# A gated recurrence whose keys come from SBUF, with two tanh calls a step

## The diff under test

Keys are stored in rows of 33 columns and read back by DMA replicated over 32 partitions for each head, as the queries are; GpSimd puts the value into column 33 (`place`). TensorE no longer takes part in the loop, and beta is no longer inverted. One tanh covers two of the four groups, without a scale. GpSimd multiplies the state by beta (`decay`, two groups a call) into `kept`, which `argument` adds. Keys and queries are projected ahead of values and betas, and stored with 16 DMAs where 64 were. Loads run two iterations ahead over four buffers where they ran one ahead over two. The removed lines stand in the kernel above.

```diff
+        keys_n = prep([P, POS, P // RN, GR, RN + 1])
+        queries_n = prep([P, POS, P // RN, GR, RN])
+        ksq = prep([P, POS // 2, P // RN, GR, RN])
+        knorm = prep([P, POS // 2 * B * RH])
+        nt_r = prep([P, 3, POS // 2 * B * RH])
+        keys = loop([P, STAGES, UNROLL, GR, RN + 1])
+        queries = loop([P, STAGES, UNROLL, GR, RN])
         SQ_0 = LAG
         sq = loop([P, SQ_0 + T, GR])
         hist = loop([P, UNROLL, GR, RN + 1])
         spent = loop([P, GR, RN + 1])
         nd = loop([P, GR])
         arg = loop([P, GR, RN])
...
+        kept = loop([P, GR, RN])
...
+        k_dram = nc.dram_tensor("k_dram", [P // RN, T, GR, RN + 1], F32, kind="Internal").ap()
+        q_dram = nc.dram_tensor("q_dram", [P // RN, T, GR, RN], F32, kind="Internal").ap()
...
+                sp.wait_ge(keys_zeroed, 1)
+                for ps in range(POS):
+                    at = slice(ps * P, (ps + 1) * P)
+                    sp.wait_ge(piece_out, PIECE[3] + (ps + 1) * B)
+                    sp.dma_start(q_dram[:, at].rearrange("h t g j -> t h (g j)"),
+                                 queries_n[:, ps].rearrange("t h g j -> t h (g j)")).then_inc(kq_stored, 16)
+                    if ps % (POS // 2) == POS // 2 - 1:
+                        half = ps // (POS // 2)
+                        sp.wait_ge(kn_ready, half + 1)
+                        for pk in range(half * (POS // 2), (half + 1) * (POS // 2)):
+                            at = slice(pk * P, (pk + 1) * P)
+                            sp.dma_start(k_dram[:, at].rearrange("h t g j -> t h (g j)"),
+                                         keys_n[:, pk].rearrange("t h g j -> t h (g j)")).then_inc(kq_stored, 16)
+                k_rows, q_rows = k_dram.rearrange("h t g j -> h (t g j)"), q_dram.rearrange("h t g j -> h (t g j)")
                 def load(it):
...
                     for h in range(P // RN):
...
+                        n = UNROLL * GR * (RN + 1)
+                        sp.dma_start(keys[h * RN:(h + 1) * RN, bass.ds(it % STAGES, 1)].rearrange("p o t g j -> p (o t g j)"),
+                                     k_rows[h, bass.ds((it % R_ITERS) * n, n)].partition_broadcast(RN)).then_inc(in_k, 16)
+                    for h in range(P // RN):
+                        n = UNROLL * GR * RN
+                        sp.dma_start(queries[h * RN:(h + 1) * RN, bass.ds(it % STAGES, 1)].rearrange("p o t g j -> p (o t g j)"),
+                                     q_rows[h, bass.ds((it % R_ITERS) * n, n)].partition_broadcast(RN)).then_inc(in_q, 16)
+                sp.wait_ge(kq_stored, 16 * STORES)
+                sp.wait_ge(piece_out, PIECE[6])
                 load(0)
+                sp.wait_ge(in_k, 64)
+                sp.wait_ge(in_q, 64)
+                load(1)
                 with sp.Fori(0, R_ITERS) as it:
...
+                    sp.wait_ge(arg_ready, it * (DUOS * UNROLL) + START)
                     sp.wait_ge(qp_ready, it * UNROLL + (START + LAG))
...
+                    sp.wait_ge(in_k, it * 64 + 128)
+                    sp.wait_ge(in_q, it * 64 + 128)
+                    load(it + AHEAD_R)
...
+                pool.wait_ge(piece_out, PIECE[2])
+                pool.memset(keys_n[:, :, :, :, RN:RN + 1], 0.0).then_inc(keys_zeroed, 1)
+                pool.wait_ge(kq_stored, 16 * STORES)
+                pool.wait_ge(piece_out, PIECE[6])
+                pool.memset(beta[:, T:T + 1, :], 0.0)
+                pool.memset(kept[:, :, :], 0.0).then_inc(decayed, DUOS)
                 pool.memset(hist[:, :, :, 0:RN], 0.0).then_inc(state, 1)
                 pool.memset(hist[:, :, :, RN:RN + 1], 1.0).then_inc(state, 1)
                 for s in range(LAG):
                     pool.memset(qprod[:, UNROLL - LAG + s, :, :], 0.0).then_inc(qp_ready, 1)
...
+                def place(it):
+                    pool.wait_ge(in_k, it * 64 + 64)
+                    pool.tensor_copy(keys[:, bass.ds(it % STAGES, 1), :, :, RN].squeeze(1),
+                                     v_neg[:, bass.ds((it % R_ITERS) * UNROLL, UNROLL), :]).then_inc(v_placed, 1)
+                def decay(it, s, d):
+                    at = slice(2 * d, 2 * d + 2)
+                    pool.wait_ge(state, it * (DUOS * UNROLL) + (DUOS * s + d + 1 + DUOS + S_0))
+                    rate = beta[:, bass.ds(it * UNROLL + s + 1, 1), at].squeeze(1).unsqueeze(2).broadcast_to([P, 2, RN])
+                    pool.tensor_tensor(kept[:, at, :], hist[:, s, at, 0:RN], rate, ALU.mult).then_inc(decayed, 1)
+                def query(it, s):
+                    if s == 0:
+                        pool.wait_ge(in_q, it * 64 + 64)
+                    if s % PAIR == 0:
+                        pool.wait_ge(sq_ready, it * PAIRS_N + (s // PAIR + 1 - (UNROLL - LAG) // PAIR + 1))
+                    pool.tensor_tensor(qprod[:, s, :, :], hist[:, s, :, 0:RN],
+                                       queries[:, bass.ds(it % STAGES, 1), s, :, :].squeeze(1),
+                                       ALU.mult).then_inc(qp_ready, 1)
+                place(0)
                 with pool.Fori(0, R_ITERS) as it:
                     for s in range(UNROLL):
...
+                        decay(it, s, 0)
+                        if s:
+                            query(it, s - 1)
+                        else:
+                            place(it + 1)
+                        decay(it, s, 1)
+                    query(it, UNROLL - 1)
...
+                kq_w = w_t[:, 1:5, :].rearrange("p (a g) (h n) -> p a h g n", a=2, n=RN)
+                for n in range(N_PIECES[3]):
+                    piece(PIECE[3] + n, lambda bank: [pe.matmul(
+                        bank[:, a * RH * RN:(a + 1) * RH * RN].rearrange("p (h g n) -> p h g n", h=P // RN, n=RN),
+                        xpT[:, n * P:(n + 1) * P], kq_w[:, a], start=True, stop=True) for a in range(2)][-1])
+                for j, first in ((4, 5), (5, 7)):
                     for n in range(N_PIECES[j]):
                         g, c = n // (SLOTS // 4), n % (SLOTS // 4)
                         piece(PIECE[j] + n, lambda bank: pe.matmul(
                             bank[:, :], w_t[:, first + g, :], xpT[:, c * BANK:(c + 1) * BANK], start=True, stop=True))
...
+                for n in range(N_PIECES[3]):
+                    bank = piece(PIECE[3] + n)[:, :].rearrange("p (a h g j) -> p a h g j", a=2, h=P // RN, j=RN)
+                    at = slice(n % B * RG, (n % B + 1) * RG)
+                    copy(keys_n[:, n // B, :, at, 0:RN], bank[:, 0])
+                    copy(queries_n[:, n // B, :, at, :], bank[:, 1]).then_inc(piece_out, 1)
+                for j, dst in ((4, v_neg), (5, beta)):
                     for n in range(N_PIECES[j]):
                         g, c = n // (SLOTS // 4), n % (SLOTS // 4)
                         bank = piece(PIECE[j] + n)[:, :].rearrange("p (s b t) -> p s b t", b=B, t=P)
                         d = dst[:, c * (BANK // B):(c + 1) * (BANK // B), g::RG].rearrange("p (s t) b -> p s b t", t=P)
...
+                        if j == 4:
                             ins = copy(d, bank, -1.0)
                         else:
                             ins = act.activation(d, bank, ACT.Sigmoid, bias=beta_bias[:, g:g + 1])
                         ins.then_inc(piece_out, 1)
...
                 act.wait_ge(state, 2)
                 with act.Fori(0, R_ITERS) as it:
                     for s in range(UNROLL):
                         if s % BLOCK == 0:
                             act.wait_ge(qp_ready, it * UNROLL + (s + START))
...
+                        for d in range(DUOS):
+                            at = slice(2 * d, 2 * d + 2)
+                            act.wait_ge(arg_ready, it * (DUOS * UNROLL) + (DUOS * s + d + 1 + START))
+                            act.activation(hist[:, s, at, 0:RN], arg[:, at, :], ACT.Tanh).then_inc(state, 1)
...
+                def key(it, s, g, n):
+                    return keys[:, bass.ds(it % STAGES, 1), s, g, 0:n].squeeze(1)
+                def delta(it, s, g):
+                    dv.scalar_tensor_tensor(out=spent[:, g, :], in0=hist[:, (s - 1) % UNROLL, g, :], scalar=-1.0,
+                                            in1=key(it, s, g, RN + 1), op0=ALU.mult, op1=ALU.mult,
+                                            accum_out=nd[:, g:g + 1]).then_inc(rdve, 1)
+                def argument(it, s, g, at):
                     dv.wait_ge(rdve, at)
...
+                    return dv.scalar_tensor_tensor(out=arg[:, g, :], in0=key(it, s, g, RN), scalar=nd[:, g:g + 1],
+                                                   in1=kept[:, g, :], op0=ALU.mult, op1=ALU.add)
                 def query_sum(rows, s):
...
                                      AX_X, ALU.add).then_inc(sq_ready, 1)
                 dv.wait_ge(state, 2)
...
+                dv.sem_inc(state, DUOS)
                 per = GR
                 with dv.Fori(0, R_ITERS) as it:
+                    dv.wait_ge(v_placed, it + 1)
```

(116 more changed lines are left out.)

34 lines of the change are left out of this document (removed).

## The computation

```python
xp = silu(einsum('btd,ed->bte', x, W_in))
k_all, v_all, q_all = proj(W_k), proj(W_v), proj(W_q)
beta_all = sigmoid(proj(W_beta) + b_beta)
S0 = zeros((b, h, n, n))

def step(S, inp):
    k, v, q, beta = inp
    kn = k / (norm(k, axis=-1, keepdims=True) + 1e-06)
    retrieved = einsum('bhij,bhj->bhi', S, kn)
    delta = v - retrieved
    S = tanh(beta[..., None] * S + delta[..., None] * kn[..., None, :])
    Sq = einsum('bhij,bhj->bhi', S, q)
    return S, Sq * silu(Sq)

_, outs = scan(step, S0, (k_all, v_all, q_all, beta_all))
y = einsum('btm,dm->btd', cell_out, W_out)   # cell_out: outs, heads side by side
```

## Where the time went without the edit

| | |
|---|---|
| median of 3 runs | 5833.05 us (5832.51 to 5833.62) |
| the profiled execution | 5831.88 us, span 5829.7 us |
| VectorE busy over the span | 4731.5 us (81%) |
| ScalarE busy | 3927.0 us (67%) |
| TensorE busy | 4430.7 us (76%) |
| GpSimd busy | 2501.0 us (43%) |
| VectorE's share of the chain that ended last | 25% |

### Profiler output for the unedited kernel

The page is one execution under the profiler, slowest core; times in us unless marked ns, Lnnn a source line. Parts: engine busy times, 40 slices in busy tenths (PEclk is TensorE's granted clock), DMA queues, the critical chain, the costliest instruction groups (busy, mean ns, idle before and its releaser), DMA issues.

```text
span 5829.7 us, 199881 instructions
## 1 busy us (share of the span) xinstructions
PE 4430.7 (76%) x63995; PEld 3021.8 (52%) x63995; DVE 4731.5 (81%) x18292; ACT 3927.0 (67%) x8278; POOL 2501.0 (43%) x3041
## 2 busy tenths in 40 slices
PE   6888888888888845555555555578888888888888
PEld 4656656565656623333333333346566665656565
DVE  6878777787778749999999999877777777777777
ACT  4656656665656637888888888656666666666666
POOL 4545545454445503333333333245454454545453
PEclk9999999999999975555555555599999999999999
DMA  3222222222222211111111111122222222222222
GB/s 86 55 69 51 57 63 57 64 56 64 56 66 55 57 34 46 45 45 45 47 46 45 45 45 45 32 62 57 63 57 64 56 56 65 57 63 57 63 57 51
DMA packets 245464, 320.43 MB, mean 55 GB/s; under 512 B 101018, under 2 KB 124400, under 8 KB 243572
## 3 DMA queue, kind: packets, MB, share of 16 engines
q1 hardware_dynamic: 245364, 318.96, 21.3%
HBM read 107.68 MB, written 5.24 MB: 19 GB/s over the span
## 4 chain that ended last, share of the span: by engine, by line
DVE 25%; PE 21%; issue 8%; ACT 4%; DVEq 2%; POOL 1%; SPq 1%; DMA 0%; POOLq 0%; ACTq 0%
DVE arena L1108 14%; PE rings L532 6%; DVE arena L1115 4%; PE psX L594 4%; PE psM L611 3%; PE rings L543 2%; DVE arena L989 2%; PE psM L637 2%; PE psX L563 2%; DVE arena L964 1%; ACT kT L757 1%; PE psM L646 1%; DVE arena L990 1%; ACT arena L757 1%; POOL arena L484 1%
## 5 line engine op out<-in xcount | busy, mean ns | idle before, releaser
L881 ACT ACTIVATE arena<-arena 128x32 f32<-128x32 f32 x4096 | 1318.6, 322 | 263.2 <-DVE arena L1115 242.5
L422 POOL TENSOR_TENSOR arena<-arena 128x512 f32<-128x512 f32 x792 | 993.5, 1276 | 825.6 <-DVE arena L964 825.6
L964 DVE TENSOR_TENSOR arena<-rings,rope_tab 128x512 f32<-128x512 f32 x1600 | 990.9, 680 | 393.5 <-ACT arena L778 393.3
L532 PE MATMUL rings<-wqkv,arena 128*128 (+1 forms) x2400 | 1166.9, 616 | 15.5 <-ACT xres L757 7.2
L430 POOL TENSOR_TENSOR arena<-arena 128x1024 f32<-128x1024 f32 x392 | 737.2, 1902 | 498.8 <-DVE arena L937 498.8
L778 ACT ACTIVATE arena<-rings 128x512 f32<-128x512 f32 x800 | 478.2, 598 | 410.2 <-PE rings L532 400.5
L484 POOL TENSOR_TENSOR arena<-arena 128x128 f32<-128x128 f32 x1024 | 440.8, 431 | 646.7 <-ACT arena L881 637.0
L532 PEld LDWEIGHTS rings<-wqkv,arena 128*128 128x128 f32 x2400 | 434.0, 194 | 413.0 <-issue 379.0
L694 PE MATMUL rings<-arena 4*128 (+1 forms) x516 | 313.2, 708 | 395.0 <-DMA arena<-kq_dram 381.5
L594 PE MATMUL psX<-arena 64*64 64x32 f32 x25088 | 497.6, 222 | 151.1 <-ACT arena L757 99.6
L757 ACT ACTIVATE arena<-rings 128x512 f32<-128x512 f32 x815 | 449.2, 603 | 231.0 <-PE rings L543 134.0
(11 more groups left out here) (130 smaller groups left out, 7997.1 us busy)
## 6 DMA issues: line engine op xcount, KB each, us to landing
arena<-v_al SPq DMA_DIRECT2D x3140, 64.0 KB, 2.0
arena<-kq_dram SPq DMA_DIRECT2D x516, 128.0 KB, 2.5
wqkv<-in_ffn_Wqkv SPq DMA_DIRECT2D x13, 1536.0 KB
wo<-in_ffn_Wo SPq DMA_DIRECT2D x52, 128.0 KB
w<-in_ffn_W SPq DMA_DIRECT2D x13, 341.0 KB
kq_dram<-arena SPq DMA_DIRECT2D x64, 64.0 KB, 2.0
arena<-kq_dram SPq DMA_DIRECT2D x129, 16.0 KB
w<-in_ffn_W SPq DMA_DIRECT2D x26, 64.0 KB
```

The source lines that it names most:

```text
L422: ins = pool.tensor_tensor(dst[:, :, a:a + h], dst[:, :, a:a + h], src[:, :, h - a:DH - a], ALU.add)
L532: pe.matmul(bank if name != "v" else bank.rearrange("p (k d) -> p k d", d=DH), xs[:, b, :], w, start=True, stop=True).then_inc(done[name, ...
L881: act.activation(hist[:, s, g, 0:RN], arg[:, g, :], ACT.Tanh, scale=betas[:, s // BLOCK, 0, s % BLOCK, g:g + 1]).then_inc(state, 1)
L964: ins = dv.tensor_tensor(dst[:, b, at:at + BANK].rearrange("p (h d) -> p h d", d=DH), src, tab, ALU.mult)
```

## Expected

The prediction took VectorE to bound the loop before and a ring of arguments, tanh and decay at 1.25 us a step after. 5833 less 257 (loop) and 60 (ahead of it) gave 5516 us, range 5390 to 5670.

## Timing with the edit

Run time went up by 4.3%.

The changed kernel takes 6084.71 us (median of 4 runs, 6083.77 to 6089.65) where the kernel before takes 5833.03 us: a ratio of 1.0433, 95% interval 1.0415 to 1.0451. It is slower by 252 us.

What follows compares the result with a forecast made beforehand.

Steps and rivals of the forecast that it cites:

- The loop is bound by VectorE, 1.50 us a step before: Recurrence of the kernel before: VectorE busy 692.59 of 700 us, 1.50 us a step, 1537 us for 1024 steps.
- VectorE stops being the bound: Recurrence loop: with keys in SBUF, VectorE needs about 1.05 us a step, less than the 1.25 us taken.
- a pitch of 0.11 us: Recurrence loop: VectorE operations with keys in SBUF start every 0.11 us, where they started every 0.16 us.
- the eight operations: Recurrence loop: VectorE's eight scalar-tensor-tensor operations a step, estimated at 0.19 us each with keys in SBUF.
- The operation that the prediction took as its measure of SBUF speed: The same VectorE operation wholly in SBUF, 0.23 us for 64 columns, set against 247 ns for 32 with PSUM keys.
- PSUM as the reason for 247 ns: Recurrence loop: VectorE's operations last 247 ns for 32 columns reading PSUM keys; in SBUF 0.19 us was estimated.
- The ring of `argument`, tanh and decay: Recurrence loop's new bound: arguments 0.3, tanh 0.35, decay 0.3 us, three handovers of 0.05 to 0.1; taken as 1.25 a step.
- the 1.05 forecast: Recurrence loop: VectorE's eight operations and half a query sum take about 1.05 us a step with keys in SBUF.
- 60 us saved ahead of the loop by fewer stores and no reciprocal: Before the loop: 16 early stores for 64 issues of 58.29 us, and no reciprocal of beta, save about 60 us.
- The strongest way to the other side: In the loop, GpSimd slows beside VectorE to 1.62 us a step; loop grows 120 us, kernel 5893 us; chance of slower 0.10.

## Review

### Why the prediction was wrong

The forecast was 5516 us, 317 us less than before; it became 252 us more. The main cause is that the keys, once in SBUF, gave VectorE's two operations of each group a second SBUF input and an address from a register. Putting the keys alone back into PSUM, with all the rest of the change kept, brought 6084.7 to 5716.6 us, below the kernel before. With the keys left in SBUF, taking away only what GpSimd reads gave back 182 us and only the register's address 63 us; both together gave back 382 us (5703.2).

- **The loop is bound by VectorE, 1.50 us a step before: right.** It went on bounding it, at 1.81 us, busy 96% of the time.
- **"VectorE stops being the bound" once the keys are in SBUF, at a pitch of 0.11 us: the step that failed.** The forecast had the eight operations start every 0.11 us; they came to about 0.2 us each (1.81 us less half a query sum of 0.33, over eight). Only a `delta` that nothing held up was followed after 0.11 us. Two things were missing: the address, below, and GpSimd. An operation with both tensors in SBUF stands still while GpSimd reads SBUF. With the true work on GpSimd a `delta` had a median of 183 ns and a longest of 469; with memsets about as long in its place (273 and 426 ns), 197 at most; with the keys in PSUM beside the true work, 190. Taking GpSimd's reads away alone brought 6084.7 to 5902.8 us. The Trainium skill has this as a rule ("SBUF — State Buffer", Who interferes with whom): a VectorE instruction with two SBUF inputs contends with a GpSimd instruction that reads SBUF, and not with one that only writes. These runs agree with it on both sides.
- **The trace of the kernel before had the sign, and the prediction did not use it.** In the attention stacks, two VectorE products of the same 1024 columns, the first with both inputs in SBUF, the second with one in PSUM (shortest/median/longest ns):

```profile
L998 DVE TENSOR_TENSOR arena<-arena x196: 1224/1226/2183, 65.8 to 5805.4; 128x1024 f32<-128x1024 f32 x196
...
L990 DVE TENSOR_TENSOR arena<-psX,arena x196: 1224/1225/1226, 59.6 to 5800.0; 128x1024 f32<-128x1024 f32 x196
```

  The same shortest time, and a longest of 2183 against 1226. The timeline of before has the longest of the first, and one of the second, each beside a GpSimd operation that reads SBUF:

```profile
69.47 2.49 POOL L422 TENSOR_TENSOR arena<-arena 128x512 f32<-128x512 f32 x2 [3.70 <-DVE arena L964]
70.55 1.22 DVE L990 TENSOR_TENSOR arena<-psX,arena 128x1024 f32<-128x1024 f32 x1
...
74.25 2.47 POOL L422 TENSOR_TENSOR arena<-arena 128x512 f32<-128x512 f32 x2 [2.29 <-DVE arena L964]
75.62 2.18 DVE L998 TENSOR_TENSOR arena<-arena 128x1024 f32<-128x1024 f32 x1
```

  Of the 196 records of the first, 93 last over 1.3 us, all of them beside GpSimd work; of the 103 short ones 100 have less than 0.1 us of it beside them. The second has GpSimd work beside 192 of its 196 records and is never longer. The operation that the prediction took as its measure of SBUF speed stood in a stretch where GpSimd was idle.
- **PSUM as the reason for 247 ns: wrong.** A `delta` takes a median of 182 ns with the keys in PSUM and 183 in SBUF, an `argument` 244 and 248 (the last beside memsets). What goes with the long record is the scalar: `argument` takes it from a column in SBUF, `delta` of before did so too (241 ns), and `delta` of after has the constant -1. The nearest pair is the `delta` of before and the one with the keys put back into PSUM: the same operation on the same inputs but for that scalar, 241 and 182 ns. No run changed the scalar alone, so this is read from these cases and not shown by itself. The SBUF operation of 0.23 us was no measure of the move.
- **The key addresses were not priced at all.** Four buffers selected by a register put a 57 ns record into VectorE's queue for each `delta`. Fixing the address alone was worth 63 us (6084.7 to 6021.7); fixing it where GpSimd reads nothing was worth 200 us (5902.8 to 5703.2).
- **The ring of `argument`, tanh and decay at 1.25 us: not the bound.** With the decay alone taken off it (`argument` adds the state itself) the kernel took 6057.6 us instead of 6084.7. Of its parts the decay was sized right, 293 ns for 0.3 us forecast; the tanh of 64 columns was forecast too long, 0.35 us for 257 ns. With both costs gone the step is 1.44 us. Of that VectorE's own pace is about 1.29 us, and not the 1.05 forecast, since an `argument` starts every 0.17 us and not every 0.11; the other 0.15 us stays open.
- **60 us saved ahead of the loop by fewer stores and no reciprocal: right, 71,** of which 2.6 lie in the first stack, so about 69.
- **The strongest way to the other side** had GpSimd slowed beside VectorE and 1.62 us a step, at a chance of 0.10. The two engines do collide over SBUF, but mainly VectorE waits: GpSimd's decay took 293 ns and its query product 441, and 292 and 432 with the keys in PSUM.

Left open: why the second stack took 11 us more in the profiled execution of the kernel after; with the same instructions it took 2080 to 2089 us, counted in the same way, in all seven experiments.

### What to carry to other kernels

Before an operand of VectorE moves from PSUM to SBUF, count the SBUF inputs of each operation and look at what GpSimd reads meanwhile: the same operation's shortest and longest record in the trace, not its mean, tell whether it is held up. In a loop of operations of 0.1 to 0.2 us, an address taken from a register is a cost of the same order as the work, and what unrolling gains by removing it can be lost again in pauses for instructions. When engines are freed from a loop, ask first what the remaining bound will then share with them.

### What the runs showed of the hardware that was not expected

- VectorE standing still behind a GpSimd read appears as a longer record (469 ns for a `delta` of 183), and in these traces not as idle time or as a wait.
- A scalar from a column in SBUF goes with about 60 ns more than a constant in VectorE's operation of 32 or 33 columns (241 to 248 against 182 to 183 ns), with the keys in PSUM and in SBUF alike. Likewise ScalarE's tanh took 322 ns for 32 columns with a scale column and 257 ns for 64 columns without one.
- Two costs of one queue are not a sum: removed alone, the standstill gave back 0.17 us a step and the register's address 0.07; removed together they gave back 0.37.
- A VectorE loop of 504 instructions had pauses of up to 3.1 us in which it waited for no other engine; one of 161 instructions had none, and the packets on the instruction queue rose from 20 to 240.
